# Moving the step maxima's cast to GpSimd and two Fourier copies to ScalarE, and joining ScalarE's paired copies, in an attention and Fourier block

**Profiler page.** The page is one execution under the profiler, slowest core; times in us unless marked ns, Lnnn a source line. Parts: engine busy times, 40 slices in busy tenths (PEclk is TensorE's granted clock), DMA queues, the critical chain, the costliest instruction groups (busy, mean ns, idle before and its releaser), DMA issues.

```text
span 149.9 us, 4924 instructions; the slowest of 8 cores (148.0 to 149.9 us)
## 1 busy us (share of the span) xinstructions
PE 140.5 (94%) x2052; PEld 98.4 (66%) x2052; DVE 113.0 (75%) x177; ACT 100.7 (67%) x209; POOL 62.2 (41%) x108
## 2 busy tenths in 40 slices
PE   5996997999989999999999999999999999999981
PEld 5952584868747765696657665766765677777850
DVE  3646979999999999989999999998699970102021
ACT  3024276743546966787787378889986879999900
POOL 7804220349996959914706500083056000650000
PEclk9999599999999999999999999999999999999998
DMA  4899999500000000000000010000000001001001
GB/s 145 193 239 262 279 263 325 147 7 2 2 1 5 1 6 0 7 0 4 2 4 0 0 42 4 0 2 5 5 0 4 0 2 42 4 0 39 4 0 35
DMA packets 7077, 7.81 MB, mean 52 GB/s; under 512 B 1040, under 2 KB 5776, under 8 KB 7056
## 3 DMA queue, kind: packets, MB, share of 16 engines
q1 hardware_dynamic: 7056, 7.51, 18.4%
HBM read 6.92 MB, written 0.52 MB: 50 GB/s over the span
## 4 chain that ended last, share of the span: by engine, by line
PE 72%; POOL 8%; DVE 6%; DMA 5%; issue 3%; ACT 3%; SPq 2%; POOLq 0%; DVEq 0%
PE psO L890 23%; PE ps L842 12%; PE ps L858 11%; PE ps L873 6%; DMA x_sb<-x_keys 5%; POOL x_sb L406 4%; PE ps L944 3%; PE ps L935 2%; DVE pmax L653 2%; PE ps L768 2%; PE ps L773 2%; PE ps L753 1%; PE ps L924 1%; PE ps L787 1%; POOL rstd L415 1%
## 5 line engine op out<-in xcount | busy, mean ns | idle before, releaser
L653 DVE TENSOR_REDUCE pmax<-ps 128x2 f32<-128x1024 f32 (+1 forms) x64 | 71.2, 1153 | 3.6 <-PE ps L842 2.3
L842 PE MATMUL ps<-k_st,q_st 64*128 64x512 f32 (+3 forms) x160 | 33.4, 417 | 1.2 <-ACT q_st L515 0.9
L532 ACT ACTIVATE prob<-ps 128x512 f32<-128x512 f32 (+3 forms) x48 | 23.1, 544 | 4.9 <-PE ps L858 4.1
L858 PE MATMUL ps<-q_st,k_st 64*128 64x512 f32 (+3 forms) x100 | 25.4, 411 | 0.0
L842 PEld LDWEIGHTS ps<-k_st,q_st 64*128 64x128 f32 x160 | 15.7, 186 | 7.1 <-issue 1.5
L532 ACT ACTIVATE x_sb<-ps 128x512 f32<-128x512 f32 (+3 forms) x36 | 16.9, 528 | 3.4 <-PE ps L858 3.3
L890 PE MATMUL psO<-prob,v_sb 128*17 128x128 f32 (+3 forms) x576 | 18.4, 264 | 0.0
L890 PEld LDWEIGHTS psO<-prob,v_sb 128*17 128x17 f32 x576 | 13.3, 97 | 4.8 <-issue 3.5
L858 PEld LDWEIGHTS ps<-q_st,k_st 64*128 64x128 f32 x100 | 12.1, 185 | 6.4 <-issue 2.7
L444 POOL TENSOR_SCALAR x_sb<-x_sb 128x256 f32<-128x256 f32 x12 | 4.8, 401 | 25.8 <-ACT x_sb L532 19.7
L540 ACT ACTIVATE prob<-ps 128x1024 f32<-128x1024 f32 x12 | 11.9, 1024 | 1.0 <-PE ps L873 1.0
(11 more groups left out here) (94 smaller groups left out, 254.5 us busy)
## 6 DMA issues: line engine op xcount, KB each, us to landing
x_sb<-x_keys SPq DMA_DIRECT2D x3, 512.0 KB, 8.5
turns<-rope SPq DMA_DIRECT2D x4, 256.0 KB, 6.3
turns<-rope SPq DMA_DIRECT2D x8, 128.0 KB, 7.5
w<-w_freq SPq DMA_DIRECT2D x1, 516.0 KB, 8.2
x_sb<-x_keys SPq DMA_DIRECT2D x2, 256.0 KB, 2.8
dft_sb<-dft SPq DMA_DIRECT2D x1, 512.0 KB, 8.5
xo<-x_own SPq DMA_DIRECT2D x1, 512.0 KB, 10.9
out_rows<-xo SPq DMA_DIRECT2D x4, 128.0 KB, 3.1
```

The source lines that it names most:

```text
L532: nc.scalar.activation(prob_slot(g)[:, h, 0:w], bank[:, 0:w], ACT.Exp).then_inc(S["s_free"], 1)
L653: nc.vector.reduce_max(flat[:, :, at], two[:, :, 0:w], AX.X).then_inc(S["a_free"], 1)
L842: last = mm(two[:, h, at:at + w], q_st[half(h), p, b * CT + t, :, :].rearrange("j r q -> j (r q)"), k_st[half(h), p, first:first + w], sta ...
L858: mm(bank[:, 0:R * w], k_st[half(h), p, t * P:(t + 1) * P], q_st[half(h), p, b * CT + s0 // QT:(b + 1) * CT, :, :].rearrange("j t r q -> j ...
```

**Starting point.**

| | before |
|---|---|
| median of 3 (lowest, highest) | 152.16 us (152.03, 152.24) |
| profiled execution: its time / its span | 151.65 us / 149.9 us |
| spans of the 8 cores | 148.0 to 149.9 us |
| PE busy | 140.5 us (94%) |
| DVE (VectorE) busy | 113.0 us (75%) |
| ACT (ScalarE) busy | 100.7 us (67%) |
| POOL (GpSimd) busy | 62.2 us (41%) |

**Computes.**

```python
xn = layernorm(x)                      # x: (2, 2048, 256)
q, k, v = xn @ wq, xn @ wk, xn @ wv    # 16 query heads, 4 key/value heads, 16 wide
q, k = rope(q), rope(k)
scores = einsum('bshd,bthd->bhst', q, k) * 0.25, causal mask
attn = softmax(scores) @ v @ wo
fourier = real(ifft(fft(xn) @ w_freq)) + bias
out = x + attn + fourier
```

**Change tried.** The cast of a step's maxima to the high part moves from VectorE to GpSimd, ahead of GpSimd's subtraction for the low part. The copies of the two Fourier products out of PSUM move from VectorE to ScalarE. The spreads of the queries are written to the bank in the order in which they are stored, so that one ScalarE copy takes the place of two; the same is done for the value rows. PLAN and BANKS are written anew: among other things the first value transposes (v) come ahead of the second chunk's transposes (t), and T stands far down in the third line.

```diff
     PLAN = (
-        "STNXStNXtkRLSOuttkmRmNmvXmuHLavaamatmFmmstSaakaRNbbHdXaabbdbbaabbtstaaaLkaRBppppbabBmmasmabbmaapbbap"
...
+        "SNXSttkuNvXRLtStkmmuRmNOmvXaHLFaaSttmmmmaaNakaRsdaaXbbubasbHbattaLabakaRbbBppMmmsabbHubabaBmmabababb"
+        "ppabLbdevsbabbbapbbapppbbabeepabbambabbpaabbbppppabbamvepaabbbppaamsmpabbbappbabbappBabbppaBabpbbabpa"
+        "BpppaBbappaabeesbbbpabBapeebbbbappbTabBbbppBaaeBBesebbBapppabbbapppabbbappbbbabbpabbbappabbbapbbbap"
...
-            if kind in ("t", "qk", "vT", "v", "ks", "qs", "b", "sh", "onT"):
+            if kind in ("t", "qk", "vT", "v", "ks", "qs", "b", "sh", "onT", "d1", "d2"):
...
-            if kind in ("a", "on", "out", "d1", "d2"):
+            if kind in ("a", "on", "out"):
...
-            def low_shift(n):
-
+            def shift_halves(n):
+
+                pool.wait_ge(S["smax_ready"], n + 1)
+                if n >= 2:
+                    pool.wait_ge(S["s_full"], S_AT["sh", n - 2] + 1)
+                nc.gpsimd.tensor_copy(shift_parts(n)[:, 0], by_region(n)).then_inc(S["shift_hi"], 1)
                 pool.wait_ge(S["shift_hi"], n + 1)
                 nc.gpsimd.tensor_tensor(shift_parts(n)[:, 1], by_region(n), shift_parts(n)[:, 0].bitcast(fp32), ALU.subtract).then_inc(S["shift_lo"], 1)
...
-                to = v_sb[:, c * CT:(c + 1) * CT, :, 0:HD].rearrange("p (a j) g d -> p j a g d", a=2)
-                for j in range(2):
-                    last = nc.scalar.activation(to[:, j, :, :, :], bank[:, j * P:(j + 1) * P].rearrange("p (a g d) -> p a g d", a=2, g=KV), ACT.Copy)
-                last.then_inc(S["s_free"], 1)
+                nc.scalar.activation(v_sb[:, c * CT:(c + 1) * CT, :, 0:HD].rearrange("p t g d -> p (t g) d"),
+                                     bank[:, 0:2 * P].rearrange("p (m d) -> p m d", d=HD), ACT.Copy).then_inc(S["s_free"], 1)
...
-                for p in range(PAIRS):
-                    last = nc.scalar.activation(q_st[:, p, c * CT:(c + 1) * CT, 2 * k:2 * k + 2, :].rearrange("p t r q -> p r t q"),
-                                                bank.rearrange("p (v r t q) -> p v r t q", r=2, v=PAIRS, t=CT)[:, p, :, :, :], ACT.Copy)
-                last.then_inc(S["s_free"], 1)
+                nc.scalar.activation(q_st[:, :, c * CT:(c + 1) * CT, 2 * k:2 * k + 2, :].rearrange("p v t r q -> p v t (r q)"),
+                                     bank.rearrange("p (v t m) -> p v t m", v=PAIRS, t=CT), ACT.Copy).then_inc(S["s_free"], 1)
...
+            def copy_first(job):
+                nc.scalar.activation(uT[:, :, :], full(job).rearrange("p (c d) -> p c d", c=KC), ACT.Copy).then_inc(S["s_free"], 1)
+
+            def copy_mix(job):
+                nc.scalar.activation(m_sb[:, :, :], full(job).rearrange("p (c d) -> p c d", c=KC), ACT.Copy).then_inc(S["s_free"], 1)
...
-                dve.wait_ge(S["smax_ready"], n + 1)
-                if n >= 2:
-                    dve.wait_ge(S["s_full"], S_AT["sh", n - 2] + 1)
-                nc.vector.tensor_copy(shift_parts(n)[:, 0], by_region(n)).then_inc(S["shift_hi"], 1)
...
-            def copy_first(job):
-                dve.wait_ge(S["a_full"], A_AT[job] + 1)
-                nc.vector.tensor_copy(uT[:, :, :], bank_at(job).rearrange("p (c d) -> p c d", c=KC)).then_inc(S["a_free"], 1)
...
+                tiles = bank[:, 0:2 * P].rearrange("p (a j m) -> p j a m", a=2, j=2)
                 for j in range(2):
-                    last = nc.tensor.transpose(bank[:, j * P:(j + 1) * P], v_T[:, c % 2, j * P:(j + 1) * P], ident[:, :])
+                    last = nc.tensor.transpose(tiles[:, j, :, :], v_T[:, c % 2, j * P:(j + 1) * P], ident[:, :])
...
-                by_head = bank.rearrange("p (v r s) -> p r v s", v=PAIRS, r=2)
+                by_head = bank.rearrange("p (v t r q) -> p r v t q", v=PAIRS, t=CT, r=2)
                 for i in range(2):
-                    mm(by_head[:, i, :, :], spread(2 * k + i, Q_HI), hi[:, c % 2, w:2 * w], start=True, stop=False)
-                    last = mm(by_head[:, i, :, :], spread(2 * k + i, Q_LO), lo[:, c % 2, w:2 * w], start=False, stop=True)
+                    mm(by_head[:, i, :, :, :], spread(2 * k + i, Q_HI), hi[:, c % 2, w:2 * w], start=True, stop=False)
+                    last = mm(by_head[:, i, :, :, :], spread(2 * k + i, Q_LO), lo[:, c % 2, w:2 * w], start=False, stop=True)
```

More of the change, by code:

```diff
@@ L53, in attention_fourier_block @@
     PLAN = (
-        "STNXStNXtkRLSOuttkmRmNmvXmuHLavaamatmFmmstSaakaRNbbHdXaabbdbbaabbtstaaaLkaRBppppbabBmmasmabbmaapbbap"
-        "bbppeBaBHpaaLseubbappaBbapppbbabamMmevmaBauabbabppabbbpsmabbappabbppbbabpabBabebabbappBabaeseaabbppb"
-        "aBpppaBbappbbapbabbapbbabppbabbabpbavebabbbpBabbppesabbppbbabbppbbabbppabbappbbapbbabpbBaeppaBappBab"
-        "pbbabbapbaBBeseBBBppppbbpBbbBppppbbBBeeppeBBbbeebbppBBbbepppppBBBpppppppeeee"
+        "SNXSttkuNvXRLtStkmmuRmNOmvXaHLFaaSttmmmmaaNakaRsdaaXbbubasbHbattaLabakaRbbBppMmmsabbHubabaBmmabababb"
+        "ppabLbdevsbabbbapbbapppbabbeepabbambabbpaabbbpppabbamvepaabbbppaamsmpabbbappbabbappBabbppaBabpbbabpa"
+        "BpppaBbappaabeesbbabpabBapeebbbbappbTabBbbppBaaeBBesebbBapppabbbapppabbbappbbbabbpabbbappabbbapbbbap"
+        "paBbappbbapbaBBppppseeBBbbppppeBbbbbeBBbbpppbbBBepppeBbbpppBbbpppBBbbpppppppeeee"
     )
     BANKS = (
[L60 to L63, removed]
+        "0123456013425601345620123401562340156234501602316045162301456234015601345260123645016201356412034560"
+        "3601245360123645023164501235642013456234015640123405634012560123456234012563401235640123456034012563"
+        "4123405612340560123450162345601236450123456034561205634012563401562013456201342560134562340123564015"
+        "6234015623401562340156234015623401562340156234012563401325640123456012"
     )
@@ L465, in _ @@
                 elif job[0] == "max":
-                    low_shift(job[1])
+                    shift_halves(job[1])
                 else:
@@ L589, in _ @@
                     high_parts(job[1])
+                elif job[0] == "d1":
+                    copy_first(job)
+                elif job[0] == "d2":
+                    copy_mix(job)
                 else:
@@ L687, in copy_sums @@
                 nc.vector.tensor_copy(oraw[:, n, :, :], psO[:, 0:2 * QB].rearrange("p (h q) -> p h q", h=2)).then_inc(S["o_copied"], 1)
-            def copy_first(job):
-                dve.wait_ge(S["a_full"], A_AT[job] + 1)
-                nc.vector.tensor_copy(uT[:, :, :], bank_at(job).rearrange("p (c d) -> p c d", c=KC)).then_inc(S["a_free"], 1)
-            def copy_mix(job):
-                dve.wait_ge(S["a_full"], A_AT[job] + 1)
-                nc.vector.tensor_copy(m_sb[:, :, :], bank_at(job).rearrange("p (c d) -> p c d", c=KC)).then_inc(S["a_free"], 1)
             nc.vector.memset(pmax[:, :, :, :, :], LOWEST).then_inc(S["dve_made"], 1)
@@ L717, in _ @@
                     add_rows(job)
-                elif job[0] == "d1":
-                    copy_first(job)
-                elif job[0] == "sums":
+                else:
                     copy_sums(job[1])
-                else:
-                    copy_mix(job)
         @block.tensor
@@ L906, in dft_first @@
                                       start=(f == 0 and d == 0), stop=(f == 1 and d == KC - 1))
-                last.then_inc(S["a_full"], 1)
+                last.then_inc(S["s_full"], 1)
             def dft_second(job):
-                pe.wait_ge(S["a_free"], A_AT["d1",] + 1)
+                pe.wait_ge(S["s_free"], S_AT["d1",] + 1)
                 bank = free_bank(job)
@@ L937, in mix_rows @@
             def mix_rows(b):
-                pe.wait_ge(S["a_free"], A_AT["d2",] + 1)
+                pe.wait_ge(S["s_free"], S_AT["d2",] + 1)
                 pe.wait_ge(S["wo_in"], 16)
```

**After the run.** New time over old: 0.9932, so faster.

| | before | after |
|---|---|---|
| median of 20 runs each (lowest, highest) | 152.34 us (151.85, 153.25) | 151.28 us (150.28, 152.41) |
| ratio to before, 95% interval | | 0.9932 (0.9912 to 0.9952) |
| profiled execution: its time / its span | 151.65 / 149.9 us | 150.81 / 149.0 us |
| span, median of the 8 cores | 148.9 us | 147.6 us |

The change makes the kernel 0.68% faster, about 1.0 us.

The account below looks back on a forecast made before the run. TensorE was taken to set the pace, with gains possible only where it idles ahead of 60 us. Terms of 0.3, 0.1 and 0.4 us sum to 0.8 us, taking 152.16 to about 151.4 us, range 149.8 to 153.0 us.

Parts of the forecast that it names:

- TensorE sets the pace, so a gain can only come back where it idles, ahead of 60 us: From 60 to 143 us TensorE is nearly always busy, so other engines' savings count only where it idles before 60 us.
- The largest such place is 12 to 24 us: TensorE idles 2.64 us from 12 to 24 us; first value transposes, run ahead of the second chunk's, gain 0.3 us there.
- The first spreads are free about 0.1 us sooner: At the start, on the path: the first query spreads were to be free about 0.1 us sooner.
- VectorE's relief shortens the start by perhaps 0.4 us: VectorE loses eight casts (1.7 us) and two Fourier copies (1.4 us), 3.1 us in all; the start shortens perhaps 0.4 us.
- 0.3 + 0.1 + 0.4 = 0.8 us: Gains on the path: value transposes in TensorE's wait 0.3, earlier spreads 0.1, VectorE's relief 0.4 us; 0.8 us in all.
- the first term: First value transposes run ahead of the second chunk's, inside TensorE's wait: 0.3 us gained.
- ScalarE's operations: ScalarE takes Fourier copies (+1.2 us), joins query copies (-1.2 us) and value copies (-0.7 us), ending 0.7 us lower.
- GpSimd's cast leaves the path of the maxima as long as it was: GpSimd takes eight casts of about 0.2 us where it waited for VectorE's, so the maxima's path keeps its length.
- The feared slower case: TensorE starved in its full stretch, two waits of 0.6 us, no start gain: 153.3 us; slower by over 0.2%: 0.29.

**Why the prediction was right in time and direction, and wrong about the place.**

**The cause of the microsecond.** The new order takes one wait of TensorE away between 24 and 48 us and shortens another, and the moved operations keep a new wait from taking their place; neither is worth anything alone. In the kernel before, the fourth chunk's transposes waited 0.4 us, at 41 us, for rows that GpSimd normalised behind masks, and a score matmul waited 0.3 us for a reduction. The new order has GpSimd normalise ahead of the masks, done at 37.6 instead of 41.0 us, and the first wait is gone on every core; for a reduction TensorE waits at most 0.2 us. With the operations moved but the old order of jobs both waits stayed on every core, and the kernel took as long as before (ratio 1.0001, 0.9977 to 1.0024). With the new order and the operations on their old engines the wait for the rows was gone, but TensorE waited 0.7 to 0.8 us on every core for the bank of the first Fourier product, whose copy stood in VectorE's queue behind rope, and the kernel was slower than before (1.0043, 1.0019 to 1.0068). With both it is 0.9932 (0.9912 to 0.9952). The core's time from the first score matmul to the last matmul went from 123.28 to 122.46 us (medians of 8 cores): 0.82 us, which lies inside what the time ratio allows (0.7 to 1.3 us of 152.34).

**"TensorE sets the pace, so a gain can only come back where it idles, ahead of 60 us": right.** On core 7 TensorE's idle time from 24 to 48 us fell from 1.00 to 0.30 us, from 48 to 60 us it went from 0.14 to 0.09 us, and from 60 to 120 us it stayed at 0.23 and 0.22 us. In four variants of the kernel after, with TensorE's order untouched, its lag behind the kernel after (n-th matmul against n-th matmul, core 1) was at the end within 0.1 us of what it had been at 44 us.

**"The largest such place is 12 to 24 us": the step that failed.** TensorE's busy time there did rise, from 9.36 to 10.27 us, and of its wait of 1.4 us for normalised rows only 0.4 us is left. But the value transposes that were put into that wait needed 0.7 us of waiting of their own, and the first score matmul began at 23.72 us before and at 23.61 us after on the two cores compared (both had the lower clock for a while). From the second chunk's first key projection to the first score matmul the cores took 6.17 us before and 6.40 us after (medians of those with the full clock there), so nothing of it was handed on. The medians over the cores, 22.48 and 22.09 us, differ by 0.39 us, but five more kernels with the new order had 22.38 to 23.44 us, so no gain can be read from them. The prediction gave 0.3 us for it; no run shows it. The gain lay from 24 to 48 us, in waits for which the prediction had no term.

**"The first spreads are free about 0.1 us sooner": near.** With the copies not joined the first score matmul came 4.18 us after the first spread, with them joined 4.12 us: 0.06 us in the new order. In the old order the new operations made it 3.70 us instead of 3.88 us.

**"VectorE's relief shortens the start by perhaps 0.4 us": mis-sized, and worth something only with the new order.** With the casts and the Fourier copies put back on VectorE in the new order, the stretch grew by 1.24 us and the ratio went from 0.9932 to 1.0066. Taken apart, the Fourier copies cost 0.57 us and the casts 0.43 us of the stretch. The first product's copy is the sharpest case: it stands behind rope in VectorE's queue, the value projection of the third chunk wants its bank, and TensorE waited 0.44 us for it, or 0.63 us with the casts back as well (core 7; 0.8 us on the slowest core). The Trainium skill, in "PSUM — Partial Sum Buffer", section "Engine vs sequencer instructions", says that the queues of ScalarE, VectorE and GpSimd are strict FIFO; the trace agrees, as VectorE's copy ran right behind rope's sum, 0.85 us after that sum's start, while ScalarE, which had been idle for 2.70 us, began its copy within 0.1 us of the end of the product. In the old order of jobs the same relief was worth nothing: VectorE then waited 2.1 us for score matmuls between 24 and 60 us instead of 0.3 us. A saving on an engine and an order that needs it can't be priced one by one and summed. That 0.3 + 0.1 + 0.4 = 0.8 us came near the measured 1.0 us is therefore in part luck: the first term was not there, the last is nothing in the old order and 1.24 us in the new one, and the waits that went were not in the sum.

**ScalarE's operations: right one by one, wrong as a load.** The joined query copy was estimated at 0.65 us and took 0.595 us, the joined value copy at 0.4 us and took 0.382 us, the Fourier copies at 0.6 us and took 0.598 us. But sixteen query copies of 0.399 us were counted as 6.4 us and eight value copies as 2.3 us, while their rows give 5.4 and 1.8 us busy: two copies in a row overlap, a pair took 0.65 us from the first start to the last end, and joining it saved 0.06 us and not 0.15 us. By the Trainium skill, "ScalarE: Activation LUTs", section "What ACT_TABLE_LOAD costs", an ACTIVATE with immediate scale and bias takes 186 ns and 0.833 ns for each element of a row, and two in a row overlap by about 93 ns; that is 0.399 us for 256 elements and 0.613 us for 512, and as an estimate from these figures joining two saves 0.09 us. The traces agree for one copy (0.399 and 0.595 us) and show the overlap. So the joins gave back 0.9 us (5.4 to 4.8 and 1.8 to 1.5 us) and not 1.9 us, and ScalarE's busy time rose from 100.7 to 101.3 us where it was to fall by 0.7 us; it did so in the old order too (101.3 us). The Fourier copies' 1.2 us less these 0.9 us make 0.3 us of it; the rest is spread over other rows. It didn't matter: with the copies taken apart again the stretch from first score to last matmul was 122.48 us, against 122.46 us.

**"GpSimd's cast leaves the path of the maxima as long as it was": right in price, too modest in effect.** The cast takes 0.191 us there and took 0.214 us on VectorE. What it frees is VectorE's place in its queue: 0.20 us between a step's last maximum and the next reduction (core 1, near 32 us). It counts where VectorE has no idle time; in the last two steps VectorE waits over 1.2 us for TensorE right behind it, with the cast or without.

**The feared slower case** was a wait of TensorE in its full stretch, behind a cast that stands behind a mask on GpSimd or behind a Fourier copy on ScalarE (two of 0.6 us on 152.16 us, which makes 153.4 us where 153.3 was written). No such wait shows: from 60 to 120 us TensorE is idle for 0.22 us, and 0.23 us before. The harm that did show was another: the new order starves TensorE once ahead of 60 us if the Fourier copy stays on VectorE.

**Open.** The casts' 0.43 us could be dated (30 to 44 us) but not tied to one wait; TensorE's records are busy across it (35.61 us of 36 from 24 to 60 us on core 7, after has 35.60). That they are two casts of 0.20 us on a VectorE without idle time fits the numbers and is argued, not shown. PLAN and BANKS were exchanged whole, so that GpSimd's normalisation ahead of the masks is what counts in the new order is read from the traces and was not tried alone. With casts and Fourier copies back the times rose by 2.0 us and the stretch by 1.24 us; the rest, if it is not scatter, lies ahead of the first score matmul, where one profiled execution can't tell. The first value transposes were not tried in their old place.

**What to carry to other kernels.**

Before you count a lighter engine as time, look for who waits for it in the order as it is: here 2.8 us less on VectorE gave nothing until the order of jobs was written for it, and that order gave less than nothing without the lighter engine. Try both parts alone. If both fail and the pair wins, list the waits of the bound engine in all four kernels: here the order removed a wait of 0.4 us and shortened one of 0.3 us but brought in one of 0.8 us, which the moved copy removed. In two kernels with the same order, lining up the n-th instruction of the bound engine shows where time is lost. Before you join two short operations in a row, take the time from the first start to the last end, not twice the mean. When a short copy out of PSUM guards a bank that the bound engine wants soon, put it on the engine that is idle at that moment, whatever the total load of the two says.

**What the runs showed of the hardware.**

In seven of the eight traces the slowest core has a mean TensorE clock of 0.985 to 0.988, below most of the others (0.993 to 1.0). In those of before and after one can see that it lost its full clock for a short time near the start. Core 0 of the kernel after (stretch, busy of the engines, TensorE clock in the third column from the right):

```profile
14.00:16.00 2.00, 1.72 (x8) 1.07 (x8) 2.00 (x6) 0.67 (x2) 0.00 (x0) 0.89 1.07 284
16.00:18.00 2.00, 1.95 (x18) 0.60 (x16) 1.90 (x4) 0.81 (x2) 0.40 (x1) 0.50 1.09 315
18.00:20.00 2.00, 2.00 (x16) 1.79 (x13) 1.97 (x9) 0.23 (x1) 0.00 (x0) 0.75 1.04 263
```

From 16 to 18 us it had 0.50, which is 1.2 GHz, after TensorE had been busy for 1.16 us of the two from 12 to 14 us; core 1 had 1.00, 2.4 GHz, throughout. The sixteen matmuls of a key projection (L762) took 1.93 us there, and 1.07 us at full clock later. That core's span is 149.0 us, the other seven have 147.4 to 147.9 us. The same thing happened on core 4 of the kernel before, whose span is 149.9 us. So the start costs the kernel more than the typical core shows, through the one core that draws the lower clock. That the gap before it is the reason was not tested.
